# Moving the next operator, the next x and the last aggregations of y in the first batch of a graph layer

### What is the reference?

```python
def hypergraph_conv(x, adj, W, b):
    H = (adj != 0).astype(x.dtype)
    w = adj.reshape(N, -1)[:, :C]                     # first row of each adj
    xw = jnp.einsum('ncd,hd->nch', x, W)
    Dn = jnp.einsum('nce,ne->nc', H, w)
    Dn = jnp.where(Dn > 0, 1.0 / Dn, 0.0)
    Be = H.sum(axis=1)
    Be = jnp.where(Be > 0, 1.0 / Be, 0.0)
    m = Be[:, :, None] * jnp.einsum('nce,nch->neh', H, xw)
    return Dn[:, :, None] * jnp.einsum('nce,neh->nch', H, m) + b

# x: 128 x 128 x 512, adj: 128 x 128 x 128, hidden width 1024, all float32
h = jax.nn.relu(hypergraph_conv(x, adj, W1, b1))
h = layer_norm(h, gamma, beta)
y = hypergraph_conv(h, adj, W2, b2)
return _layernorm(x + (y + x), axis=-1)
```

### What was edited?

In the first batch, `operator(1)` moves from after hidden tile 6 into the projection of the second graph, its transposes from the first graph to the third, and the four steps of `aggregate_x(1, ...)` from the ends of graphs 0 to 3 to places within and after graphs 2 and 3. The statistics, the column sums and the first aggregations of y move later with them, and the aggregation of y of the third graph moves behind the first hidden tile of batch 1. On VectorE, `edge_scales(1)` and `scale_operator(1)` move from inside the hidden loop to its end, `add_beta` is spread differently, and the finishing of the third graph (`finish_graph`) goes to batch 1. In all batches after the first, ScalarE instead of VectorE scales the first two graphs' edges; in all batches ScalarE scales the last two graphs of the operator (`scale_last_graphs`). The list of semaphores and counts is left out.

```diff
...
 
                 of_batch = pieces(b)
-                if i == 0 and ht == (3 if first else 1) and not last_batch:
+                if (i, ht) == (1, 2) and first:
+                    operator(b + 1)
+                if (i, ht) == ((2, 0) if first else (0, 1)) and not last_batch:
                     transpose_operator(b + 1)
-
-                if (i, ht) == (1, 6 if first else 2):
+                if (i, ht) == (2, 5) and first:
+                    aggregate_x(b + 1, 0)
+                if (i, ht) == (3, 3) and first:
+                    aggregate_x(b + 1, 2)
+
+                if (i, ht) == ((2, 3) if first else (1, 2)):
                     statistics(b, last_batch)
-                if (i, ht) == (2, 1) and first:
+                if (i, ht) == (2, 4) and first:
                     column_sums()
-                if (i, ht) == (2, 5) and first:
+                if (i, ht) == (2, 7) and first:
                     weight_beta()
-                if (i, ht) == ((3, 2) if first else (2, 4 if last_batch else 3)):
+                if (i, ht) == ((3, 6) if first else (2, 4 if last_batch else 3)):
                     aggregate_y(b, of_batch[0])
-                if (i, ht) == (3, 6) and first:
-                    aggregate_y(b, of_batch[1])
 
...
                 for ht in range(W1_TILES if first else 0, HT):
                     hidden(b, ht)
-                    if ht == 1:
+                    if ht == 0 and b == 1:
+                        aggregate_y(b - 1, pieces(b - 1)[-2])
+                    if ht == (2 if b == 1 else 1):
                         aggregate_y(b - 1, pieces(b - 1)[-1])
-                    if ht == (6 if first else 5) and not last_batch:
+                    if ht == 5 and not first and not last_batch:
                         operator(b + 1)
...
                 for i, piece in enumerate(of_batch):
                     project(b, i, piece, first, last_batch)
-                    if not last_batch:
+                    if first and i > 1:
+                        aggregate_x(b + 1, 2 * i - 3)
+                    elif not first and not last_batch:
                         aggregate_x(b + 1, i)
-                    if i == 2 and not first:
+                    if i == (3 if first else 2):
                         aggregate_y(b, of_batch[1])
-                    if i == 3 and not last_batch:
+                    if i == 3 and not first and not last_batch:
                         aggregate_y(b, of_batch[2])
...
 
                     act.wait_ge(s_done, 2 * b)
+                for half, ready in enumerate((beht_first_ready, beht_last_ready)):
+                    if b == 0 and half == 0:
+                        continue
+                    for g in range(half * HALF, (half + 1) * HALF):
+                        last = act.activation(beht_w[:, g, :P], ht_sb[:, g], ACT.Copy, scale=be[:, g:g + 1])
+                    last.then_inc(ready, 1)
+
+            def scale_last_graphs(b):
+                act.wait_ge(s_done, 2 * b + 2)
+                act.wait_ge(d_steps, D_STEPS * (b + 1))
+                if b > 0:
+
+                    act.wait_ge(gt_done, 2 * b)
                 for g in range(HALF, GB):
-                    last = act.activation(beht_w[:, g, :P], ht_sb[:, g], ACT.Copy, scale=be[:, g:g + 1])
-                last.then_inc(beht_last_ready, 1)
+                    last = act.activation(g_sb[:, g], s_and_d[1][:, g - HALF, :P], ACT.Copy, scale=drec[:, g:g + 1])
+                last.then_inc(g_last_ready, 1)
 
...
             act.activation(ones_r[:], ones[:], ACT.Copy).then_inc(ones_r_ready, 1)
             scale_edges(0)
+            scale_last_graphs(0)
             split_w1(0)
...
                 for ht in range(HT):
                     relu(b, ht)
-                    if ht == 1 and not first:
+                    if ht == (2 if b == 1 else 1) and not first:
                         last_norm(b - 1, GB - 2)
-                    if ht == 2:
+                    if ht == (3 if b == 1 else 2):
                         split_gt(b)
-                    if ht == 3 and not first:
+                    if ht == (4 if b == 1 else 3) and not first:
                         last_norm(b - 1, GB - 1)
-                    if ht == 3 and not last_batch:
+                    if ht == 3 and not first and not last_batch:
                         scale_edges(b + 1)
+                    if ht == 6 and not first and not last_batch:
+                        scale_last_graphs(b + 1)
                     if first and ht < HT - 3:
                         split_w2(ht + 3)
+                if first:
+                    scale_edges(b + 1)
+                    scale_last_graphs(b + 1)
                 if not last_batch:
                     copy_gt(b + 1)
                 if first:
-                    split_at(b + 1, 0)
-
                     act.wait_ge(gamma_steps, HT)
...
                     act.wait_ge(colsum_done, 1)
                     act.activation(cbb[:], p_agg[:], ACT.Copy).then_inc(cbb_ready, 1)
+                    split_at(b + 1, 0)
                     act.wait_ge(w2beta_done, 1)
...
                        .then_inc(ht_ready, 1)
                 dve.tensor_copy(beht_w[:, :, P], adjt_sb[:, :, 0]).then_inc(w_ready, 1)
-                for half, graphs in enumerate(halves):
-                    dve.wait_ge(ht_ready, 2 * b + half + 1)
-                    dve.tensor_reduce(deg[:, graphs], ht_sb[:, graphs], AX.X, ALU.add).then_inc(be_steps, 1)
-                for half, graphs in enumerate(halves):
-                    dve.wait_ge(be_steps, n + half + 1)
-                    dve.tensor_scalar(degs[:, graphs], deg[:, graphs], 1.0, None, ALU.max).then_inc(be_steps, 1)
-                for half, graphs in enumerate(halves):
-                    dve.wait_ge(be_steps, n + half + 3)
-                    dve.reciprocal(be[:, graphs], degs[:, graphs]).then_inc(be_steps, 1)
-                dve.wait_ge(be_steps, n + BE_STEPS - 1)
-                for g in range(HALF):
-                    last = dve.tensor_scalar(beht_w[:, g, :P], ht_sb[:, g], be[:, g:g + 1], None, ALU.mult)
-                last.then_inc(beht_first_ready, 1)
+                dve.wait_ge(ht_ready, 2 * b + 2)
+                dve.tensor_reduce(deg, ht_sb[:], AX.X, ALU.add).then_inc(be_steps, 1)
+                dve.wait_ge(be_steps, n + 1)
+                dve.tensor_scalar(degs, deg, 1.0, None, ALU.max).then_inc(be_steps, 1)
+                dve.wait_ge(be_steps, n + 2)
+                dve.reciprocal(be, degs).then_inc(be_steps, 1)
+                if b == 0:
+                    dve.wait_ge(be_steps, n + BE_STEPS)
+                    for g in range(HALF):
+                        last = dve.tensor_scalar(beht_w[:, g, :P], ht_sb[:, g], be[:, g:g + 1], None, ALU.mult)
+                    last.then_inc(beht_first_ready, 1)
 
...
                     dve.wait_ge(d_steps, n + 3 * half + 1)
                     dve.reciprocal(drec[:, graphs], dsafe[:, graphs]).then_inc(d_steps, 1)
+                last_graphs = halves[1]
+                dve.wait_ge(d_steps, n + D_STEPS - 1)
+                dve.tensor_tensor(drec[:, last_graphs], drec[:, last_graphs], above[:, last_graphs], ALU.mult)\
+                   .then_inc(d_steps, 1)
                 if b > 0:
 
                     dve.wait_ge(gt_done, 2 * b)
-                for half in range(2):
-                    dve.wait_ge(d_steps, n + 3 * half + 3)
-                    for i in range(HALF):
-                        g = half * HALF + i
-                        last = dve.tensor_scalar(g_sb[:, g], s_and_d[half][:, i, :P], above[:, g:g + 1],
-                                                 drec[:, g:g + 1], ALU.mult, ALU.mult)
-                    last.then_inc(g_ready, 1)
+                for g in range(HALF):
+                    last = dve.tensor_scalar(g_sb[:, g], s_and_d[0][:, g, :P], above[:, g:g + 1],
+                                             drec[:, g:g + 1], ALU.mult, ALU.mult)
+                last.then_inc(g_first_ready, 1)
 
...
 
 
-            split_w2_after = {0: (0, 1), 1: (2, 3), 3: (4,), 4: (5,), 6: (6, 7)}
+            split_w2_after = {0: (0, 1), 1: (2, 3), 3: (4,), 4: (5,), 5: (6,), 6: (7,)}
 
 
             residual_after = (3, 4)
-            beta_after = (0, 1, 3, 4)
+            beta_after = (2, 4, 5, 6)
+
+            def finish_graph(b, piece):
+                add_residual(b, piece)
+                piece_statistics(piece)
+                graph_statistics(piece)
+                graph_variance(b, piece.g)
 
...
                     if ht > 1:
                         add_square(b, ht - 1)
-                    if ht == 1 and not first:
-                        before = pieces(b - 1)[-1]
-                        add_residual(b - 1, before)
-                        piece_statistics(before)
-                        graph_statistics(before)
-                        graph_variance(b - 1, GB - 1)
+                    if ht == 0 and b == 1:
```

(46 more changed lines are left out.)

### What did one profiled run look like?

One profiled execution on the slowest core, in us unless ns is written; L12 is line 12 of the kernel. 1 busy time (PEld: TensorE's weight loads), 2 busy tenths in 40 slices (PEclk: granted clock), 3 DMA queues, 4 the chain that ended last, 5 costly groups with the idle time before them and its releaser, 6 DMA issues.

```text
span 240.7 us, 3843 instructions; the slowest of 8 cores (239.3 to 240.7 us)
## 1 busy us (share of the span) xinstructions
PE 223.5 (93%) x1065; PEld 184.4 (77%) x1065; DVE 182.7 (76%) x387; ACT 109.2 (45%) x180; POOL 36.5 (15%) x48
## 2 busy tenths in 40 slices
PE   7659999879989999999999999999999999999981
PEld 7558888658867788888888888888888888888770
DVE  3515999999899869994875579994885479757782
ACT  2156897912141597740222678630222777601221
POOL 1035021000201215000101322001021250001023
PEclk9968999999999999999999999999999999999998
DMA  5997501040000000830230004000000004000013
GB/s 74 275 267 223 170 1 44 10 168 0 0 0 3 0 1 11 247 138 0 62 116 0 0 3 170 6 1 4 0 0 0 3 1 174 0 3 0 0 53 123
DMA packets 10212, 14.15 MB, mean 59 GB/s; under 512 B 848, under 2 KB 4944, under 8 KB 10192
## 3 DMA queue, kind: packets, MB, share of 16 engines
q1 hardware_dynamic: 10192, 13.91, 18.8%
HBM read 9.71 MB, written 4.19 MB: 58 GB/s over the span
## 4 chain that ended last, share of the span: by engine, by line
PE 63%; DVE 16%; issue 9%; DMA 4%; ACT 4%; DVEq 1%; SPq 1%; POOLq 0%; POOL 0%; ACTq 0%
PE p_main L319 10%; PE p_main L318 10%; PE p_main L323 10%; PE p_main L445 6%; PE p_main L447 6%; PE p_main L446 6%; PE p_at L310 5%; DMA t_sb<-w1t 4%; DVE centred L670 2%; DVE ys L771 2%; PE p_stat L446 2%; PE p_stat L445 2%; PE p_stat L447 2%; DVE w2l L660 1%; PE p_agg L402 1%
## 5 line engine op out<-in xcount | busy, mean ns | idle before, releaser
L318 PE MATMUL p_main<-ath,w1h 128*128 128x512 f32 x128 | 51.6, 403 | 0.0
L319 PE MATMUL p_main<-ath,w1l 128*128 128x512 f32 x128 | 51.0, 398 | 0.0
L323 PE MATMUL p_main<-atl,w1h 128*128 128x512 f32 x128 | 50.1, 397 | 0.0
L445 PE MATMUL p_main<-w2h,rh 128*128 128x512 f32 x96 | 39.1, 408 | 0.9 <-DVE w2l L660 0.5
L447 PE MATMUL p_main<-w2h,rl 128*128 128x512 f32 x96 | 37.9, 395 | 0.0
L446 PE MATMUL p_main<-w2l,rh 128*128 128x512 f32 x96 | 37.8, 394 | 0.0
L846 DVE TENSOR_TENSOR rl<-rr,rh 128x512 fp32r<-128x512 f32 x32 | 22.3, 697 | 11.4 <-ACT rr L532 11.3
L323 PEld LDWEIGHTS p_main<-atl,w1h 128*128 128x128 f32 x128 | 24.4, 190 | 5.8
L318 PEld LDWEIGHTS p_main<-ath,w1h 128*128 128x128 f32 x128 | 24.4, 190 | 5.5
L319 PEld LDWEIGHTS p_main<-ath,w1l 128*128 128x128 f32 x128 | 24.4, 191 | 5.5
L592 ACT ACTIVATE yh<-ys 128x512 fp32r<-128x512 f32 x15 | 9.5, 632 | 40.7 <-DVE ys L771 40.7
(11 more groups left out here) (124 smaller groups left out, 350.5 us busy)
## 6 DMA issues: line engine op xcount, KB each, us to landing
x_sb<-x SPq DMA_DIRECT2D x4, 1024.0 KB, 7.4
out<-t_sb SPq DMA_DIRECT2D x3, 1024.0 KB, 4.4
adjt_sb<-adjt SPq DMA_DIRECT2D x8, 128.0 KB, 3.5
t_sb<-w1t SPq DMA_DIRECT2D x2, 512.0 KB, 10.8
resid<-w1t SPq DMA_DIRECT2D x2, 512.0 KB, 12.6
x_sb<-w2t SPq DMA_DIRECT2D x1, 1024.0 KB, 9.6
t_sb<-w2t SPq DMA_DIRECT2D x1, 1024.0 KB, 6.9
out<-t_sb SPq DMA_DIRECT2D x4, 256.0 KB, 2.0
```

What stands on the lines that cost most here:

```text
L318: pe.matmul(p_main[ht % MAIN][:], w1h[:, dt, cols], ath[:, dt], start=dt == 0, stop=False)
L319: pe.matmul(p_main[ht % MAIN][:], w1l[:, dt, cols], ath[:, dt], start=False, stop=False)
L323: last = pe.matmul(p_main[ht % MAIN][:], w1h[:, dt, cols], atl[:, dt], start=False, stop=dt == DT - 1)
L445: pe.matmul(acc, rh[:, ht, rows], w2h[:, ht, piece.cols], start=ht == 0, stop=False)
```

### How long did it take before?

| | before |
|---|---|
| median time, us | 242.24 |
| lowest time, us | 241.41 |
| the profiled execution's own time, us | 242.22 |
| its span on the slowest core, us | 240.7 |
| TensorE matmul busy, us (share) | 223.5 (93%) |
| VectorE busy, us (share) | 182.7 (76%) |
| ScalarE busy, us (share) | 109.2 (45%) |
| GpSimd busy, us (share) | 36.5 (15%) |

### What happened to the run time?

The kernel now needs 1.7% more time.

The changed kernel is slower. Four timed runs took 245.17 to 247.24 us, with a median of 245.75 us. In the same measurement the kernel before took 241.41 and 242.24 us; two further runs of it, at 263.72 and 264.54 us, fell in a slower state of the chip and do not enter the ratio. The ratio to the kernel before is 1.0173, with a 95% interval of 1.0141 to 1.0206, some 4 us. A second set of four on another occasion gave 1.0154 (1.0111 to 1.0198). The profiled run took 245.27 us, with a span of 243.7 us on its slowest core, core 7, against 242.22 and 240.7 us before.

What follows compares the result with a forecast made beforehand. The prediction took TensorE to bound the kernel, busy for 93% of the span. VectorE's shed scalings, 0.48 and 0.72 us, made 1.2 us off 242.2, so 241.0 us, with a range of 238.7 to 242.7 us.

Steps and rivals of the forecast that it cites:

- four scalings: VectorE, between the hidden tiles and the second batch: loses two scalings of edges and two of the operator, 1.2 us together.
- three of TensorE's waits: First batch's projection: waits for the scaled operator (1.3 us), w2l and rl (0.5 and 0.4) should go, 2.2 us.
- a new wait of TensorE at the column sums: Ahead of the column sums and first normalisation, behind operator, gamma and beta sums in one chain: about 1 us.
- It should come about 1.2 us earlier: VectorE's atl of the next x's last quarter, before at 80.61 us, needed by batch 1's first hidden tile: 1.2 us earlier.
- new wait for beta's product: VectorE, in the chain ahead of the column sums and first normalisation: would wait about 1 us for beta's product.
- a way to a slower kernel: Beta's product and column sums wait for each other; last atl some 2 us later, second batch starts late: 244.2 us.
- VectorE's total work binds whatever the order: First-to-second projection stage: with both splits earlier, waits reappear at y's next aggregation or hidden tiles, 242 to 245 us; no chance given.

### Why was the prediction wrong?

The prediction was 241.0 us, 238.7 to 242.7; the time was 245.75 us in the median, 1.7% slower than before. Its sum was one term: VectorE sheds four scalings, 1.2 us, so its last split of the next x comes 1.2 us earlier, and the kernel ends that much earlier.

- **The main cause.** In the first hidden tile of the second batch TensorE waits twice, for 2.06 and 1.05 us, for the last quarter of the next x (ScalarE's rounded copy `ath` and VectorE's rest `atl`), and on most cores its granted clock then falls from 1.00 to 0.50 (2.4 to 1.2 GHz) for some 3 to 7 us. With the waits kept but filled with small matmuls, so that the clock stayed, the ratio to the kernel before went from 1.0154 to 1.0072: the clock costs about 2.0 us (0.0082 of 241.95 us). With the waits taken away as well, by making both halves of that quarter earlier, it went to 1.0012 (0.9995 to 1.0030), in another measurement with its own runs of the kernel before: the waits cost about 1.5 us more. Together that is 3.4 of the 3.7 us that 1.0154 stands for.
- **Right in the main: which waits go.** The prediction let three of TensorE's waits during the first projection go, 2.2 us together: for the scaled operator of the next batch, and for VectorE's splits of W2 (`w2l`) and of the hidden tiles (`rl`). The first two went, 1.8 us; the last stayed, at 0.6 us. It foresaw a new wait of TensorE at the column sums, of about 1 us: 0.8 us was measured, with another 0.7 us at the operator that it had not named.
- **Wrong: the step that failed.** "It should come about 1.2 us earlier", of VectorE's last split. Work taken off VectorE was counted as time. The split started at 80.35 us on the profiled core, against 80.61 us. But the first projection itself began earlier, at 42.00 instead of 44.05 us, so the split came later in the stage: 38.35 us after that start against 36.56 us, or about 1 us later once 0.8 us is taken off for the next operator's matmuls, which the change moved into this stage. Two things in VectorE's timeline account for it, though neither was tested by itself. Its new wait for beta's product was 1.65 us where the prediction had put about 1 us and left it out of its sum; that is more than the 1.2 us of scalings that VectorE shed, so its first weighted y came no earlier. And from there to the last split it needs 14.08 us instead of 13.24 us, as three residual additions of 0.7 us stand there in place of one; the prediction had no term for them.
- **Wrong: what the split is measured against.** The aggregation of the third y moved behind the tile, and TensorE, rid of several earlier waits, reached the tile at 75.08 instead of 79.31 us. The input came hardly sooner, so the time won ahead became a wait. Before, the split ended at 81.27 us and the matmul that needs it started at 81.86 us, without a wait: the aggregation and earlier waits of at most 1.3 us had held TensorE back for long enough.
- **Missing: the clock.** The prediction named a way to a slower kernel, a last `atl` some 2 us late and 244.2 us. That was the right mechanism, and its time would have been near the 243.2 us measured with the clock held up. What it left out is that a wait can cost more than its length: TensorE's waits of over 0.3 us in the stage from the first projection to the second batch's add up to 5.3 us, against 3.9 us before, a difference of 1.4 us; yet that stage grew by 3.2 to 4.5 us on the cores whose clock fell, and by 1.7 us on the one whose clock did not (against 59.3 us before, with the moved 0.8 us of operator taken off).
- **A rival that fell.** That VectorE's total work binds whatever the order does not hold for the loss: with ScalarE's copy and VectorE's rest of the last quarter, and one residual addition, moved ahead and no work removed, the kernel took 241.95 us against 241.83 us before, so the loss was gone. It holds for the gain that did not come: even so the kernel is only level with the one before, as waits of 1.12 and 0.66 us turned up further on.

The Trainium skill says in "TensorE: Matmul & The Clock Gate", Part 1 (the HAM clock gate), that the array runs at half its rate by default and that activity releases it. The trace agrees: 0.50 behind the waits, and 1.00 again once matmuls had followed each other for a while.

### What carries over to other kernels?

When work is moved to shorten waits, follow the moved order to the next place where the busiest engine needs an input from the end of another engine's list; small spread waits may be cheaper than the same time in one place. Read the granted clock and the count of matmuls in a window beside the busy time, since a core at half clock looks fully busy. Of two waits in a row, mend the one that would still end last with the other gone: here moving ScalarE's copy alone left the stage at 63.1 to 64.5 us.

### What did the runs show of the hardware?

- Not every core's clock falls for the same waits: with 2.06 and 1.05 us in one tile, seven cores of eight fell in one execution and six in the other, and the three cores that kept it had the same waits to within 0.02 us. Where it fell it stayed at 0.50 for some 3 us on three cores of each execution, which took 63.3 to 63.4 us for the stage, and for some 7 us on the others, which took 64.1 to 64.6 us; core 7 had the long fall in one execution and the short one in the other. The Trainium skill says in "TensorE: Matmul & The Clock Gate", Part 1 (the HAM clock gate), that the moment at which the clock is released varies from run to run; these two executions agree.
- A fall of the clock costs little where TensorE would have waited anyway. In the kernel before, core 1 fell to half clock too, behind waits of 1.26 and 0.23 us for the scaled operator, and the seven other cores did not. Its later waits for `w2l` and `rl`, 0.49 and 0.44 us on core 5, shrank below 0.3 us, and its stage took 59.5 us against 59.2 to 59.3 us, at most 0.3 us more. Two windows of that core, where TensorE counts as busy throughout:

```profile
48.00:50.00 2.00, 2.00 (x8) 1.22 (x6) 2.00 (x5) 0.39 (x1) 0.00 (x0) 0.74 0.59 161
50.00:52.00 2.00, 2.00 (x5) 1.28 (x5) 2.00 (x5) 0.00 (x0) 0.00 (x0) 0.50 0.13 50
```

- The clock's fall cost 1.5 to 2.8 us of the stage where it came, differing from core to core; the time, which is the slowest core's, lost about 2.0 us by it.
